# One stage moved by a round, and new issue orders on five engines, in a decoder layer that is pipelined by hand

### Which function is being tuned?

```
x = layernorm(x + self_attention(x))          # 16 heads causal, 4 heads over 50 pooled latents, a gate mixes the two
x = layernorm(x + cross_attention(x, ctx))    # 16 heads of 16
x = layernorm(x + experts(x))                 # 8 experts, each token to one, capacity 200

# cross attention, per sequence
qh = heads(x   @ Wq.T + bq); qh = layernorm(qh, q_gamma, q_beta) / 4
kh = heads(ctx @ Wk.T + bk); kh = layernorm(kh, k_gamma, k_beta)
vh = heads(ctx @ Wv.T + bv)                   # "the values"
out = softmax(qh @ kh.T) @ vh  @ Wp.T + bp
```

### Which lines change?

The values become a stage of their own, V, with offset 0: sequence n's values are projected in round n instead of n-1. Their two steps are called V5 and V6. V5 (tiles 0 and 1) goes on PE between X13, X14 and B5, V6 (tile 2) between A6 and A7. The order of steps is new on every engine; no instruction is added or taken away. `load_c` waits for V6 of sequence n, which is now of the same round, and stands behind `stack_keys`, ahead of `stack_queries`. `MAXIMA` and `SCORES` keep their order. In the diff below context is left out; the orders after the change are given whole where they are short.

```
-OFFSET = {"T": -2, "Y": -1, "X": 0, "K": 1, "A": 2, "B": 1}
+OFFSET = {"T": -2, "Y": -1, "X": 0, "V": 0, "K": 1, "A": 2, "B": 1}
-MISC = ["A1", "A2", "K1", "B1", "T2", "K2", "B2", "T3", "K3", "T4", "B3", "K4", "B4", "T5", "A4",
-        "B5", "T6", "X1", "B6", "B7", "Y1", "K5", "Y2", "A6", "K6", "A7"]
+MISC = ["B1", "A1", "A2", "K1", "T2", "T3", "B2", "K2", "K3", "T4", "B3", "K4", "T5", "B4", "A4", "V5", "B5",
+        "T6", "B6", "X1", "B7", "Y1", "A6", "V6", "A7", "Y2"]
...
 # load_c
-                sp.wait_ge(filled["K6"], after)
+                sp.wait_ge(filled["V6"], after)
 # SP
                 if it.n + 2 < B:
-                    load_c(Seq(it.n + 2, it.j))
                     load_n(Seq(it.n + 2, it.j))
                 if it.has("A"):
                     stack_self(it)
                 if it.has("K"):
                     stack_keys(it)
+                if it.n + 2 < B:
+                    load_c(Seq(it.n + 2, it.j))
                 if it.has("B"):
                     stack_queries(it)
 # POOL
-                if b: gate_remote(Bs, it)
-                if b: mix(Bs)
+                if b: gate_remote(Bs, it); mix(Bs); query_low(it)
                 if t: keep_x2(T)
+                if b: x1_bias(Bs)
                 if t: scatter(T)
-                if b: query_low(it); x1_bias(Bs)
 # PE, K56 becomes V56 of stage V; its round after the change, in order:
+  B1  Y0  A1 A2  K1  X0  Y1  X1  T2  X2  Y2  X3 X4  T3  X5  B2  Y3  X6  K2  X7 X8  K3  Y4  T4  X9  B3  X10  K4
+  X11 X12  T5  As0  Y5  B4  Y6  As1 A4  X13 X14  V5  B5  Y7  self_scores0  T6  X15  B6  X1(MISC)  self_scores1
+  B7  self_scores2  Y1(MISC)  A6  V6  A7  Y2(MISC)
 # ACT
-                if y: cross_exp(it, 0)
-                if k: K12(it, 0)
-                if b: copy_out("B1", it, latT[:], lambda ps: ps[0:64, 0:S])
+                if b: copy_out("B1", it, latT[:], lambda ps: ps[0:64, 0:S])
                 if y: cross_exp(it, 0)
                 if k: K12(it, 0)
                 if t: copy_out("T2", it, OxT[:], halves)
+                if y: cross_exp(it, 1)
                 if a: self_hi(it)
-                if k: K12(it, 1)
-                if y: cross_exp(it, 1); cross_exp(it, 2)
+                if y: cross_exp(it, 2); cross_exp(it, 3)
                 if t: rstd(it.of("T"), rs2, ln2, mv2, t_ln, t_rs)
-                if k: K34(it, 0)
                 if b: gate_exp(it)
+                if k: K12(it, 1); K34(it, 0)
...
                 if a: A4(it)
+                if v: values(it, [0, 1])
                 if b: copy_out("B5", it, x1T[:], halves)
...
+  # to the end: Y7  high_k1  self_exp0  B6  router_exp  X1  self_exp1  self_exp2  B7  Y1 copy  high_q  A6 copy  values[2]
 # DVE
-                if x: cross_max(it, 2); cross_max(it, 3); cross_max(it, 4); cross_max(it, 5)
+                if x: cross_max(it, 0); cross_max(it, 1); cross_max(it, 2); cross_max(it, 3); cross_max(it, 4)
+                if x: cross_max(it, 5)
                 if b: B2(it)
+                if x: cross_max(it, 6)
                 if t: T3(it)
                 if b: gate_sum(it)
                 if t: norm2(it)
-                if x: cross_max(it, 6); cross_max(it, 7)
+                if x: cross_max(it, 7)
                 if b: gating(it)
...
+                if a: self_max(it, 0)
                 if b: B4(it)
-                if a: self_max(it, 0)
-                if k: key_norm(it, 1)
                 if a: self_max(it, 1)
                 if t: route_to(it)
+                if x: cross_max(it, 13)
+                if k: key_norm(it, 1)
                 if b: norm1(it)
...
                 if b: queries(it)
+                if a: A7(it)
                 if y: Y2(it)
-                if a: A7(it)
```

More of the change, by code:

```diff
@@ L56 @@
 FIRST, LAST = -2, B + 1
-OFFSET = {"T": -2, "Y": -1, "X": 0, "K": 1, "A": 2, "B": 1}
-MISC = ["A1", "A2", "K1", "B1", "T2", "K2", "B2", "T3", "K3", "T4", "B3", "K4", "B4", "T5", "A4",
-        "B5", "T6", "X1", "B6", "B7", "Y1", "K5", "Y2", "A6", "K6", "A7"]
-MAXIMA = ["X0", "X1", "X2", "X3", "X4", "X5", "X6", "X7", "X8", "X9", "X10", "X11", "X12", "As0",
-          "As1", "X13", "X14", "X15"]
+OFFSET = {"T": -2, "Y": -1, "X": 0, "V": 0, "K": 1, "A": 2, "B": 1}
+MISC = ["B1", "A1", "A2", "K1", "T2", "T3", "B2", "K2", "K3", "T4", "B3", "K4", "T5", "B4", "A4", "V5", "B5",
+        "T6", "B6", "X1", "B7", "Y1", "A6", "V6", "A7", "Y2"]
+MAXIMA = ["X0", "X1", "X2", "X3", "X4", "X5", "X6", "X7", "X8", "X9", "X10", "X11", "X12", "As0", "As1",
+          "X13", "X14", "X15"]
 SCORES = ["Y0", "Y1", "Y2", "Y3", "Y4", "Y5", "Y6", "Y7", "As0", "As1", "As2"]
@@ L955, in K34, with V56 @@
                 pe.matmul(ps[:, 0:M], average[:], sqk[:, t], start=True, stop=True).then_inc(filled[step], 1)
-            def K56(it, tiles):
-                step, b = ("K5" if tiles[0] == 0 else "K6"), it.of("K")
+            def V56(it, tiles):
+                step, b = ("V5" if tiles[0] == 0 else "V6"), it.of("V")
                 p, ps = b.parity, enter(step, it)
@@ L1045, in body @@
             def body(it):
-                a, k, b, x, y, t = (it.has(stage) for stage in "AKBXYT")
+                a, k, b, x, y, t, v = (it.has(stage) for stage in "AKBXYTV")
+                if b: B1(it)
+                if y: cross_scores(it, 0)
                 if a: A1(it); A2(it)
-                if y: cross_scores(it, 0)
                 if k: K12(it, 0)
-                if x: cross_maximum(it, 0); cross_maximum(it, 1)
-                if b: B1(it)
+                if x: cross_maximum(it, 0)
+                if y: cross_scores(it, 1)
+                if x: cross_maximum(it, 1)
                 if t: T2(it)
                 if x: cross_maximum(it, 2)
-                if k: K12(it, 1)
[L1055 to L1061, removed]
+                if y: cross_scores(it, 2)
+                if x: cross_maximum(it, 3); cross_maximum(it, 4)
+                if t: T3(it)
+                if x: cross_maximum(it, 5)
+                if b: B2(it)
+                if y: cross_scores(it, 3)
+                if x: cross_maximum(it, 6)
+                if k: K12(it, 1)
+                if x: cross_maximum(it, 7); cross_maximum(it, 8)
                 if k: K34(it, 0)
-                if x: cross_maximum(it, 7); cross_maximum(it, 8)
+                if y: cross_scores(it, 4)
                 if t: T4(it)
@@ L1298, in body @@
                 if b: copy_out("B5", it, x1T[:], halves)
                 if y: cross_exp(it, 7)
+                if k: high_k(it, 1)
+                if a: self_exp(it, 0)
+                if b: B6(it)
+                if t: router_exp(it)
                 if x: X1(it)
-                if b: B6(it)
-                if a: self_exp(it, 0); self_exp(it, 1)
+                if a: self_exp(it, 1); self_exp(it, 2)
                 if b: B7(it)
-                if a: self_exp(it, 2)
+                if y: copy_out("Y1", it, OxU[:], lambda ps: ps[:, 0:4 * S], (filled["Y2"], it.of("Y").done(back=1)))
@@ L1305, in body @@
                 if b: high_q(it)
-                if y: copy_out("Y1", it, OxU[:], lambda ps: ps[:, 0:4 * S], (filled["Y2"], it.of("Y").done(back=1)))
-                if k: values(it, [0, 1])
                 if a: copy_out("A6", it, OsT[:], lambda ps: ps[:, 0:5 * S], (filled["A7"], it.of("A").done(back=1)))
-                if k: values(it, [2])
+                if v: values(it, [2])
             iterations(act, body)
```

47 lines of the change are left out of this document (20 added, 27 removed).

### Where does the old version spend its time?

One profiled execution on the slowest core, in us unless ns is written; L12 is line 12 of the kernel. 1 busy time (PEld: TensorE's weight loads), 2 busy tenths in 40 slices (PEclk: granted clock), 3 DMA queues, 4 the chain that ended last, 5 costly groups with the idle time before them and its releaser, 6 DMA issues.

```text
span 1655.7 us, 34010 instructions
## 1 busy us (share of the span) xinstructions
PE 1302.4 (79%) x11098; PEld 956.2 (58%) x11098; DVE 830.3 (50%) x2482; ACT 676.3 (41%) x1611; POOL 346.3 (21%) x485
## 2 busy tenths in 40 slices
PE   2577888788888878888888888887888888875886
PEld 2345666566565555555655566565555556554775
DVE  4255455555555555555555555555555555533332
ACT  0234444444444444444444444444444444533111
POOL 2122222221122222222222221122222222110111
PEclk8678777877777787888878787778777887755998
DMA  5233333323332232233333233332233233115452
GB/s 167 49 77 78 78 80 80 76 69 69 79 79 67 70 74 75 68 70 79 79 79 79 69 72 68 79 79 68 69 74 75 67 71 76 45 35 178 161 180 73
DMA packets 187013, 134.99 MB, mean 82 GB/s; under 512 B 95799, under 2 KB 182763, under 8 KB 186735
## 3 DMA queue, kind: packets, MB, share of 16 engines
q1 hardware_dynamic: 181778, 127.50, 30.7%
q0 software_dynamic: 3200, 6.61, 1.3%
q10 hardware_dynamic: 1984, 0.23, 0.1%
HBM read 91.06 MB, written 43.00 MB: 81 GB/s over the span
## 4 chain that ended last, share of the span: by engine, by line
PE 60%; issue 13%; DVE 9%; ACT 6%; POOL 6%; DMA 2%; ACTq 1%; SPq 1%; DVEq 0%; POOLq 0%
PE MI L809 12%; PE MI L810 11%; PE MI L1006 4%; PE MX L1122 3%; PE MX L975 3%; PE ST L993 3%; PE ST L870 3%; DVE negmax_x L1428 3%; DVE negmax_s L1421 3%; PE ST L875 3%; PE MX L837 2%; PE MI L955 2%; PE MX L843 2%; POOL mixed L711 2%; PE MI L919 2%
## 5 line engine op out<-in xcount | busy, mean ns | idle before, releaser
L1428 DVE TENSOR_REDUCE negmax_x<-MX 100x1 bf16<-100x361 f32 x512 | 258.0, 531 | 187.2 <-PE MX L975 185.1
L975 PE MATMUL MX<-stacked,Qst 96*128 96x361 f16 x512 | 180.5, 386 | 101.1 <-DVE negmax_x L1428 65.0
L1191 ACT ACTIVATE wide<-ST 128x800 f32<-128x800 f32 (+1 forms) x256 | 166.5, 665 | 144.9 <-PE ST L993 144.9
L975 PEld LDWEIGHTS MX<-stacked,Qst 96*128 96x128 f16 x512 | 52.6, 109 | 174.5 <-DVE negmax_x L1428 101.1
L993 PE MATMUL ST<-Qst,stacked 112*128 112x200 f16 x768 | 132.4, 301 | 0.2 <-ACT wide L1191 0.2
L700 POOL TENSOR_TENSOR QKhl<-QK,QKhl 128x900 f16<-128x900 f32 x32 | 60.5, 1892 | 182.8 <-ACT QKhl L1198 182.8
L993 PEld LDWEIGHTS ST<-Qst,stacked 112*128 112x128 f16 x768 | 82.2, 122 | 26.6 <-issue 11.2
L837 PE MATMUL MX<-mask_q,identb 100*128 100x400 bf16 (+1 forms) x128 | 43.0, 424 | 65.1 <-DVE negmax_s L1421 27.9
L1485 DVE TENSOR_TENSOR qn<-qc,rsq 128x200 f32<-128x200 f32 x32 | 11.8, 367 | 163.3 <-ACT rsq L1250 163.3
L1006 PE MATMUL MI<-wide,Vx 128*32 128x100 f32 (+1 forms) x3072 | 78.5, 261 | 1.3 <-ACT wide L1191 1.3
L734 POOL COPY x2w<-extra 100x2 f32 (+1 forms) x32 | 8.0, 248 | 340.8 <-issue 328.5
(11 more groups left out here) (259 smaller groups left out, 3050.5 us busy)
## 6 DMA issues: line engine op xcount, KB each, us to landing
stacked<-key_halves SPq DMA_DIRECT2D x96, 180.5 KB, 4.4
self_halves<-QKhl SPq DMA_DIRECT2D x32, 450.0 KB, 3.0
cT<-in_cT SPq DMA_DIRECT2D x32, 361.0 KB, 3.8
key_halves<-Khl SPq DMA_DIRECT2D x32, 361.0 KB
self_stack<-self_halves SPq DMA_DIRECT2D x64, 150.0 KB, 3.9
Qst<-query_halves SPq DMA_DIRECT2D x96, 100.0 KB, 2.6
early<-in_w SPq DMA_DIRECT2D x8, 1024.0 KB
self_stack<-self_halves SPq DMA_DIRECT2D x32, 225.0 KB, 3.8
```

Of the source, the lines that this page charges most:

```text
L975: pe.matmul(MX[:, n % 2, 0:M], Qst[p][0:96, n * S:n * S + 128], Kst[p][0:96, n // 2 * M:(n // 2 + 1) * M], start=True, stop=True).then_inc ...
L1191: act.activation(cross_part(Px, u), ST[0:n, first:first + 2, 0:width], ACT.Exp).then_inc(st_exp, 1)
L1428: dve.tensor_reduce(negmax_x[:, n:n + 1], MX[0:S, n % 2, 0:M], X, ALU.max, negate=True).then_inc(max_read, 1)
```

### How fast was the old version?

| | |
|---|---|
| time, median of 3 runs | 1654.99 us (1653.84 to 1660.99) |
| the profiled execution's own time | 1657.47 us |
| its span, first to last instruction | 1655.7 us |
| PE / DVE / ACT / POOL busy, share of the span | 79% / 50% / 41% / 21% |
| granted PE clock, mean over the span | 0.80 |

### What did the forecast say?

PE was taken to bound each 44.17 us round, losing 7.9 us idle and more at the low clock. Legs of 19.9 + 5.6 + 3.0 + 13.4 = 41.9 us, 2.3 less, times 28 (64 us) gave 1590 us, range 1520 to 1660.

### Did it help?

Faster: a run takes 5.6% less time than it did.

The changed kernel takes 1565.11 us (median of four runs, 1558.71 to 1569.08); the kernel before 1655.97 (four runs, the three of the table above among them). The ratio is 0.944 with an interval of 0.941 to 0.947: faster by 5.6%. The forecast was 1590, its range 1520 to 1660. The profiled execution took 1558.71 us, its span is 1556.9 (before: 1657.47 and 1655.7), so the difference of the two profiles, 98.8 us, is a little more than that of the medians.

A forecast was written before the change was run, and what follows sets the result against it.

The forecast's parts named there:

- the four legs: One round cut at A1, As0, A4, B5 and the next A1: forecast 19.9, 5.6, 3.0 and 13.4 us.
- To As0: From A1 to As0: 19.9 us, 2.5 less than before, set by the stack's reload, PE dry for 2 to 3 us.
- As0 to A4: From As0 to A4's transpose, with B4 moved in: 4.8 us at full clock, 6.9 at low, taken as 5.6.
- A4 to B5: V5 goes here: 2.5 us by DVE, 4.0 by PE at low clock, taken as 3.0, 2 us more.
- B5 to A1: The round's end without V5, with B1 and Y0: 15.8 us at the old clock, 13.4 with the clock partly back.
- the 3.2 us: Saving behind B5 if PE's 7.5 us of work ran at full clock, in 4.3; three quarters of it taken.
- the waits of 2.0 us: New waits from B5 to A1: A7 0.45, B1 0.5, A1 0.3 and X1 0.75 us.
- The context and the queries: `load_c` waits for V6 ahead of the query write: 7.8 us left for the queries, about 3 us of cover for K1.
- the upper case: The query write lands 1.8 us later behind the context, making X0 up to 0.9 us late; a round of 42.6 us.
- The held clock: Rival: every leg at its lower end, a round of 39.6 us, 4.6 less, so 1526 us; chance 0.20.
- The bad seam: Rival: waits at the round's end drop the clock in A1, A2, K1; a round of 46.6 us, 1722; chance 0.17.
- The moved holes: Rival: holes only change place, low clock from As0 through B7; a round of 44.2 us, 1655; chance 0.13.

The follow-up runs named there:

- the first experiment: The changed kernel with V5 put back to the end of PE's round, between Y1 and A6, its copies on ACT behind `high_q`: 1667.6 us, ratio 1.0075.
- the old orders: The kernel before with only the values moved one round later, V5 ahead of B5, V6 between A6 and A7, `load_c` behind `stack_keys`: 1754.06 us, ratio 1.058.
- the two lines of As0: PE's As0 in an ordinary and a far longer round of the changed kernel with `self_hi` ahead of K12(0) on ACT, second run: 1471.46 us.
- the kernels with the shorter rounds: The changed kernel with `self_hi` early and the context's load between query write and reload, 1482.03 us; also with T3 ahead of X6 on DVE, 1479.37 us.
- one instruction of ACT: The changed kernel with `self_hi` moved ahead of K12(0), T2's copy and Y1's exponential on ACT: 1469.8 us, once more 1471.46 us, ratio 0.887.
- three further edits: On the kernel with early `self_hi`: Y5, B4, Y6 ahead of As0, 1480.47 us; context between write and reload, 1482.03; besides that, T3 ahead of X6, 1479.37.
- the long rounds: Rounds in which the clock fell, in the changed kernel with `self_hi` ahead of K12(0) on ACT: 1471.46 us in its second run.

### Why was the prediction right, and where its sizes were off?

The mechanism held: values out of the end of the round into a hole that the new order of DVE opens, and less time at the low clock. The forecast round was 41.9 us, the measured one 41.0; the four legs miss by 0.1, 1.2, -0.7 and -1.5 us, which partly cancel. 0.9 us times 28 is about the 25 us between 1590 and 1565, but that it fits so well is chance. The sum took 2.3 us off the one round of 44.17, where the mean is 44.40 (0.23 times 28, 6.4 us), and had nothing for filling, draining and experts (2.5). Against these 8.9 us, the profiled execution after lies 6.4 us below its median, where the sum put the median 2.5 us below the profile. By its steps:

- *To As0: right.* 19.9 forecast, 19.97 measured; ended by the DMA of `self_stack`, with PE dry for 2 to 3 us ahead of it (2.54). K2's new wait of about 1 us is 0.96. One reason was wrong: I had `self_lo` earlier by 0.3 us, and it is later by 0.2. And the leg is not shorter for a hole removed: its idle time is 5.41 us in the mean, before 5.20. PE's busy time in it is 2.6 us less. About 1.0 of that, by the lengths of these steps at the full clock, is that B1, Y0 and B4 have left the leg and T5 has joined it; the rest is the clock (0.85 to 0.97). The hole moved from the middle of the leg, where 5.75 us at 0.53 followed it, to its end.
- *As0 to A4: the upper end.* 5.6 forecast between 4.8 and 6.9; measured 6.77. I had let the clock come back within the stretch, as it did from 818.90 before; it does not (0.63). With V5 ahead of As0 the leg took 4.54 at 1.00, so both ends were sized well, and the choice between them was wrong.
- *A4 to B5: below the lower end.* 3.0 forecast from 2.5 to 4.0; measured 2.34. V5 runs at the full clock, 1.98 us (823.09 to 825.07), and DVE needs about as long with V5 as without (2.34 in both in the mean). That V5 fills a hole which the new order itself makes was right, and the first experiment shows it.
- *B5 to A1: the term that was mis-sized most.* 13.4 forecast, 11.89 measured, 1.5 us below and beneath even the lower end of 12.6. Two parts of it, 0.8 and 0.9 us (a little more than the whole): the clock is full for the whole leg, where I took three quarters of the 3.2 us; and of the waits of 2.0 us, those of A7 (0.45) and A1 (0.3) did not come, B1's is 0.63 and X1's 0.48, 1.1 in all. The holding clock is the filled hole's doing: with V5 at the end the leg ran at 0.80, with V5's work both in the middle and at the end at 0.99.
- *The context and the queries.* The write's landing went to 3.9 us, as the upper case had it (1.8 more), and X0 is 0.65 us late instead of up to 0.9; placed ahead of the context, the write gives 0.46 us a round back. The cause was not the one that I weighed, the write behind the context in its queue: with the context in ACT's queue it took 4.2 us all the same. For that cause I drew on the Trainium skill ("DMA: Bandwidth & Descriptors", section "Queues, rings and completion order"), that each DMA engine takes an issuing queue's descriptors in ring order. The Trainium skill says in the section "Issuing engines are not separate DMA queues" of the same page that transfers of all issuing engines run on the same DMA engines and interleave. The 4.2 us agree with that sentence.
- *The rivals.* The held clock came true in the last two legs and not in the second. The bad seam did not come in the changed kernel. In the old orders a round of 47.5 us came (46.6 for the seam), but by another way: the clock held in A1, A2 and K1 and fell behind X0's wait, and V5 ran at the low clock. The moved holes came true in part, and in a way that I had not put so: nearly all of PE's idle time is still there (7.84 against 8.03 us in the mean), and the round is faster all the same, since less of PE's work runs at the low clock.

What is open: why a hole of about 1 us ahead of As0 is followed by the low clock in some rounds and not in others. Its size does not decide it, as the two lines of As0 show; ahead of As0 the kernel after idles 1.98 to 3.65 us in the 23 rounds, and the low clock followed in every one. And why the kernels with the shorter rounds have more falls was not tried by itself. Nor were the new orders taken apart: the runs test them as a whole, with V5 in three places, and do not tell which of the moved steps are needed.

### What carries over to other kernels?

Read a round as PE's busy time, its idle time and the granted clock, not as waits alone: here 5.6% came with the idle time nearly unchanged, by taking short work, which nobody waits for soon, out of a dense stretch and putting it into a hole that the new orders leave on PE; two such holes were worth almost the same. Before filling a hole, ask which chain ends it: here one instruction of ACT, at the head of a way through POOL, a write and five reloads, was worth as much again as the whole change. And after each gain measure the whole time again: here three further edits that shortened a wait gained nothing, in two of them because the clock fell more often.

### What was not expected of the hardware?

- A write of 200 KB that lands in 2.0 us alone takes 3.9 behind a load of 361 KB, and 4.2 when the load comes from another engine's queue; issued 0.6 us ahead of the load it takes 2.5. In these runs it counts which is issued first, and not whose queue it is.
- In the long rounds the clock stayed at its lower level (0.50) from As0 to B5, and the same matmuls took 36.15 us of PE's busy time instead of 30.80, so that one such fall costs 4.9 us of a round of 37.4.
- The same step behind the same idle time of 1.06 us took 0.59 us in one round and 1.01 us in another: a time line of one round says little of how often a kernel will lose the clock, so look at many rounds, and at more than one execution (3 and 7 falls in 23 rounds of the same kernel).
